# Attention: the first of two row-score blocks moved to the head of the step

**Profiler page.** The page is one execution under the profiler, slowest core; times in us unless marked ns, Lnnn a source line. Parts: engine busy times, 40 slices in busy tenths (PEclk is TensorE's granted clock), DMA queues, the critical chain, the costliest instruction groups (busy, mean ns, idle before and its releaser), DMA issues. The chain is left out here.

```text
span 2356.5 us, 42501 instructions
## 1 busy us (share of the span) xinstructions
PE 2167.2 (92%) x13914; PEld 1434.9 (61%) x13914; DVE 1794.7 (76%) x4355; ACT 1493.5 (63%) x2635; POOL 1591.0 (68%) x1756
## 2 busy tenths in 40 slices
PE   3999999999999999999999659999999999996994
PEld 2666666666666666666666336666666666664883
DVE  6777777777777777777776458888888888884995
ACT  4545454555455545555554638888888888896883
POOL 5666666666667666766676627887888788883563
PEclk9999999999999999999999869999999999998997
DMA  5000000000000000000000010000000000000554
GB/s 180 25 3 4 2 4 2 3 3 4 2 3 3 4 3 2 4 3 3 2 1 1 28 30 11 17 11 20 16 11 15 20 11 15 7 7 27 163 166 142
DMA packets 59060, 57.50 MB, mean 24 GB/s; under 512 B 9953, under 2 KB 44193, under 8 KB 58721
## 3 DMA queue, kind: packets, MB, share of 16 engines
q1 hardware_dynamic: 52800, 42.54, 6.0%
q0 software_dynamic: 4992, 10.30, 1.3%
q10 hardware_dynamic: 1056, 2.10, 0.3%
HBM read 36.31 MB, written 18.60 MB: 23 GB/s over the span
## 5 line engine op out<-in xcount | busy, mean ns | idle before, releaser
L728 ACT ACTIVATE probT<-score_t 128x512 f32<-128x512 f32 (+3 forms) x768 | 335.2, 489 | 560.3 <-PE score_t L578 556.1
L993 POOL TENSOR_TENSOR prob_sum<-prob_sum,probT 128x1024 f32<-128x1024 f32 (+3 forms) x256 | 415.9, 1625 | 50.0 <-ACT probT L728 26.7
L824 DVE TENSOR_REDUCE neg_part<-work 128x2 f32<-128x1024 f32 (+3 forms) x256 | 250.4, 1021 | 131.7 <-PE work L558 131.7
L590 PE MATMUL av<-probT,v_sb 128*64 128x512 f32 (+3 forms) x1536 | 288.4, 496 | 0.0
L1616 PE MATMUL l_bank<-l_h,l_w 128*128 128x512 f32 x512 | 230.4, 593 | 1.0 <-ACT l_x L1720 1.0
L1748 DVE TENSOR_SCALAR l_xhat<-l_bank,l_mv,l_rstd 128x128 f32<-128x128 f32 x512 | 173.1, 401 | 47.0 <-POOL l_rstd L1508 40.7
L1665 ACT ACTIVATE l_h<-l_bank,l_col 128x512 f32<-128x512 f32 x256 | 175.4, 687 | 23.4 <-PE l_bank L1583 22.3
L985 POOL TENSOR_SCALAR_AFFINE_SELECT probT<-probT 128x256 f32<-128x256 f32 x256 | 119.5, 467 | 96.3 <-ACT probT L728 96.2
L590 PEld LDWEIGHTS av<-probT,v_sb 128*64 128x64 f32 x1536 | 96.0, 136 | 141.0 <-issue 108.6
L1000 POOL TENSOR_TENSOR prob_sum<-probT 128x768 f32<-128x768 f32 x64 | 136.1, 2127 | 53.9 <-ACT probT L728 53.9
L824 DVE TENSOR_REDUCE neg_max<-work 128x2 f32<-128x256 f32 (+3 forms) x128 | 103.3, 826 | 84.7 <-PE work L558 84.7
(11 more groups left out here) (301 smaller groups left out, 6104.2 us busy)
## 6 DMA issues: line engine op xcount, KB each, us to landing
e_w_raw<-in_e_w SPq DMA_DIRECT2D x46, 256.0 KB
sorted_rows<-sink SPq DMA_DIRECT2D x1, 6072.0 KB, 19.2
e_rows<-sorted_rows SPq DMA_DIRECT2D x23, 264.0 KB, 3.3
l_w<-in_l_w SPq DMA_DIRECT2D x16, 256.0 KB, 2.9
resid<-in_x SPq DMA_DIRECT2D x4, 512.0 KB, 7.7
ffn_x_raw<-in_x SPq DMA_DIRECT2D x32, 64.0 KB, 1.8
out<-resid SPq DMA_DIRECT2D x8, 256.0 KB, 2.3
w_raw<-in_wqkv SPq DMA_DIRECT2D x1, 1536.0 KB, 8.4
```

The lines of the kernel that those rows point to most:

```text
L590: ins = pe.matmul(av[half(h), c0:CH], v_sb[:, t // 2 % 2, j, t % 2 * P + h * DH:t % 2 * P + h * DH + DH], probT[:, n % RING, h, c0:CH], st ...
L728: act.activation(probT[:, n % RING, h, c0:CH], st[:, (2 * n + h) % 3, c0:CH], ACT.Exp, scale=SCALE)\
L824: slots.release(dve.tensor_reduce(to.rearrange("p h a -> p (h a)"), work[:, slots.at("rows", n, r), :, 0:width], AX.X, ALU.max, negate=Tru ...
L993: pool.tensor_tensor(to, to, slot, ALU.add).then_inc(summed.sem, 1)
```

**Starting point.**

- time, median of 3 runs: 2361.34 us (2359.91 to 2363.95)
- the profiled execution's own time: 2358.35 us
- its span: 2356.5 us
- TensorE busy over the span: 2167.2 us (92%)
- TensorE busy, 65 to 1290 us (attention): 1203.88 of 1225.00 us, granted clock 1.00
- VectorE, ScalarE, GpSimd busy in the same stretch: 901.65, 625.81, 817.47 us

**Task.**

```python
Q, K, V = (QKVh[:, :, 0], QKVh[:, :, 1], QKVh[:, :, 2])
scores = jnp.einsum('bhqd,bhkd->bhqk', Q, K) / math.sqrt(HEAD_DIM)
scores = scores + mask[None, None]              # causal
m = jnp.max(scores, axis=-1, keepdims=True)
z = jnp.exp(scores - m)
S = z / (jnp.sum(z, axis=-1, keepdims=True) + ghost.reshape(1, -1, 1, 1))
A = jnp.einsum('bhqk,bhkd->bhqd', S, V)
```

**Change tried.** In each of the five steps of a turn, the first row-score block of the next turn is issued ahead of the first key-row unit; the second one stays between the two units.

```diff
                 for step in range(1, 6):
+                    if then:
+                        rows(n, 2 * step - 2)
                     if now:
                         scores(t, 2 * step)
                     if then:
-                        rows(n, 2 * step - 2)
                         rows(n, 2 * step - 1)
                     if now:
                         scores(t, 2 * step + 1)
```

**Estimate beforehand.** TensorE bounds the attention stage; 1.0 us of stalls per turn over 31 turns adds 31 us, cleared waits remove 12 us, so 19 us slower: 2380 us, range 2369 to 2390, slower with chance 0.85.

**After the run.** The kernel needs nearly the same time, 0.5% more.

| | before | after |
|---|---|---|
| time, median of 5 runs | 2361.65 us (2359.91 to 2363.95) | 2373.69 us (2371.97 to 2376.28) |
| the profiled execution's own time | 2358.35 us | 2372.67 us |
| its span | 2356.5 us | 2370.8 us |

The kernel is slower by 12.0 us: ratio 1.005, 95% interval 1.0036 to 1.0065, which is 8.5 to 15.4 us. The number of instructions is the same, 42501.

The account below looks back on a forecast made before the run.

Parts of the forecast that it names:

- TensorE bounds the attention stage: Attention stage, 65 to 1290 us: TensorE busy 1203.88 of 1225 us, so order moves the time only through waits.
- The second key-row unit will wait for the first exponential: Each step: three score buffers, two per unit, so one row-score block must cover the exponential; step 3 needs 0.85 us.
- Stalls of 0.44 us in step 3, 0.32 in step 4: Between key-row units: 128-column block fills 0.41 us in step 3, 0.53 in step 4; 31 us added over 31 turns.
- The first exponential was taken as half of its pair: ScalarE in step 3: a pair takes 1.09 us, so the first exponential was put at about 0.55 us.
- VectorE's earlier maximum frees the second buffer: Feed-forward blocks behind steps 4 and 5: second work buffer comes free sooner, clearing waits of 8.4 + 3.6 = 12 us.
- The other moved block finds its inputs and buffer ready: The other block that the change moves: its inputs and buffer are ready; no time was given for it.

**Why the prediction was right, and which of its sizes were off.**

The forecast was slower by 19 us, at 2380 us; measured were 12 us, 2373.69 us. In what follows a key-row unit is what one call of `scores` issues on TensorE, and a row-score block what one call of `rows` issues. The steps of the forecast, one by one:

- *TensorE bounds the attention stage, so only waits gained or lost there count.* Right: from 65 to 1290 us it is busy 1203.88 us before and 1205.27 after, at a granted clock of 1.00 in both, and the whole difference lies in the five steps of a turn, 39.45 us before and 39.97 after, a turn's other parts agreeing within 0.01 us.
- *The second key-row unit will wait for the first exponential, since one row-score block instead of two stands between.* Right, and this is the main cause of the slowdown. In step 3 the second unit starts 0.66 us after the last matmul of the narrow row-score block starts, in place of 0.11 us, mean of 30 turns; step 3 is 0.53 us longer, as much as the whole turn (0.52). With the move made in step 3 alone the kernel is slower by 0.87% (17 to 24 us), more than with the whole change; its trace puts 18 us of that into the attention stage, against 15 with the whole change.
- *Stalls of 0.44 us in step 3, 0.32 in step 4, with 0.06 us for the release at each, and 0.1 over steps 1 and 2: 1.0 us per turn.* Somewhat small: from start to start, the unit came later by 0.55 us in step 3, 0.40 in step 4, 0.18 in step 1 and about 0.07 in step 2, 1.2 us in all, or 37 us in 31 turns for 31. Most of what was missing lies in steps 1 and 2, 0.25 us for 0.1. The first exponential was taken as half of its pair, 0.55 us; the longest in the trace of after is 0.60 us, since the two of a pair overlap.
- *VectorE's earlier maximum frees the second buffer, and 12 us of waits go.* The mechanism is right, since the waits are gone from the view; this is the term that was mis-sized, and the main reason why the measured slowdown is the smaller. The view lists only the time in which TensorE was empty by the modelled end of the matmul before it. From start to start, the feed-forward block of step 4 came 0.43 us earlier behind the block before it, where 0.27 us were listed; the transpose ahead of it in step 4 came about 0.15 us earlier too, and so did the feed-forward block of step 5, on average over all turns. So the removed part is about 0.7 us per turn, some 22 us in 31 turns, not 12. With the move made in steps 4 and 5 alone the kernel is faster by 0.31% (4 to 10 us); by the forecast's sizes, 0.38 us of stall against 12 us of waits, it would have come out even.
- *The other moved block finds its inputs and buffer ready.* Right: the waits besides the exponential's come to 1.7 us in all from 60 to 1305 us, and the same ones came to 1.9 us before.

Both sizes were too small, by about 6 and 10 us, and as one is added and the other taken off, the errors offset; that the sum stayed in its range is in part luck. The timelines also give the whole sum. Up to the start of the second unit the five steps together are 1.13 us longer per turn. Behind that start they are 0.61 us shorter: steps 1, 4 and 5 gain 0.10, 0.55 and 0.10 us, steps 2 and 3 lose 0.13. Together that is the turn's 0.52 us. The gain in step 1 and the loss behind the unit in step 2 stood in no term of the forecast. What the times leave open: the traces put 15.1 us into the attention stage and -0.8 us behind it, while the medians differ by 12.0; the interval of 8.5 to 15.4 us holds them all, and where the medians' difference lies stays open.

That the wait is for the exponential, the view of waits names; that its length is set by it, is borne out by leaving a wider block between the units of step 3 (512 columns for 128): the second unit still started 0.93 us after the first had left TensorE, and step 3 became 0.24 us shorter. This rests on the trace: by its time, 1.0036 of before (1.0022 to 1.0051), that kernel can't be told from the change itself. The same exchange of blocks without the move gave 0.9999 of the time.

The Trainium skill, in "Perfetto Trace Analysis", section "Optimizing Scalar/DVE Operations", says that where ScalarE isn't saturated but causes bubbles on other engines, breaking its instructions up may let the work be completed sooner; ScalarE was such a case here, busy 614.16 of 1225 us in the kernel after while TensorE waited for it 17.9 us in that stretch, but no run tried it.

**What to carry to other kernels.**

When work is moved from between two dependent pieces, compare what is left between with the whole way through the other engine (here 0.93 to 0.96 us: 0.31 us to the start of the exponential, up to 0.60 us for it, and its release), step by step, since the blocks differ in width: the same move was worth 0.31% where it cleared another wait (steps 4 and 5 alone), and cost 0.87% where it left a narrow block alone between the units (step 3 alone). Size a wait that will vanish from start to start of the instructions around it, and not by the idle time that a view lists. And a block that is put in as a cover brings its own waits: ask first when its buffer comes free.

**What the runs showed of the hardware.**

A wait of TensorE costs more than its listed idle time. In step 3 after the change 0.36 us are listed before the stalled unit, but it starts 0.66 us after the last matmul ahead of it (599.21 to 599.87) instead of 0.11, so it comes 0.55 us later. The difference is that matmul's own tail: the profile gives it 0.30 us, and without a wait the next unit starts while it still runs, as in these two lines of the kernel before:

```profile
593.15 0.30 PE L558 MATMUL work<-k_high,q_low 64*128 64x128 f32 x1
593.25 0.49 PE L572 MATMUL score_t<-q_high,k_high 64*128 64x512 f32 x2
```

The listed idle time starts only at its end (0.66 less 0.30 is 0.36). The Trainium skill, in "TensorE: Matmul & The Clock Gate", section "Step-by-step: what each phase is for", says that a matmul's drain overlaps the fill of the next one, and that a single isolated matmul can't hide its drain; the rows agree, though the ends of matmuls are modelled.

The stalled unit's first pair of matmuls also holds the engine longer, 0.33 us (599.87 to 600.20), where the first unit of the same step takes 0.23 right behind a row-score block (597.99 to 598.22). That is no mark of a wait alone: right behind `values`, with no wait listed, it is 0.34 us too, in the kernel before:

```profile
591.14 0.50 PE L572 MATMUL score_t<-q_high,k_high 64*128 64x512 f32 x2
591.48 0.40 PE L574 MATMUL score_t<-q_high,k_low 64*128 64x512 f32 x2
```

The same VectorE operation took 2.47 us in one turn of the kernel before (L890) and 0.34 us in that turn of the kernel after (L891). What GpSimd did beside it differs. These are rows of the kernel after, first of VectorE, then of GpSimd:

```profile
600.27 0.34 DVE L891 TENSOR_SCALAR ffn_h_tmp<-ffn_h_tmp 128x352 f32<-128x352 f32 x1
600.64 2.57 DVE L922 TENSOR_TENSOR ffn_h_tmp<-ffn_h_tmp 128x352 f32<-128x352 f32 x1
```

```profile
597.49 2.38 POOL L1001 TENSOR_TENSOR prob_sum<-probT 128x1024 f32<-128x1024 f32 x1 [1.17 <-ACT probT L729]
600.38 2.45 POOL L994 TENSOR_TENSOR prob_sum<-prob_sum,probT 128x1024 f32<-128x1024 f32 x1 [0.52 <-ACT probT L729]
```

The short one starts in the pause between GpSimd's two sums, and the next one, on as many elements, takes 2.57 us and lies under the second sum. In the kernel before that next operation (L921) took 0.53 us, from 599.07, and GpSimd's second sum had ended at 598.83. TensorE didn't wait for either, and no run separates the cause.
